# Cross-attention logits on two strips of 64 rows of the array, with the mask as a bias of the exponential

## What was changed

- Turned keys `kxT` and queries `qxT` now fill 128 rows. The rotated keys are written twice side by side, so that one turn puts them on rows 0 to 63 and on 64 to 127. The queries are turned two heads at a time: head 2u lands on rows 0 to 63, head 2u+1 on rows 64 to 127.
- Every logits matmul runs on one of the two strips of 64 rows, and the two strips write to different PSUM banks. For the exponential a key tile is two fp32 matmuls of 224 columns instead of one of 448.
- The diagonals of all tiles are added first, by four bf16 matmuls, and not after each tile. The semaphore for ScalarE rises after two tiles and after the third.
- For the maximum, the mask is added by a bf16 matmul of its own on each strip (`mask_step` holds BIG and -BIG in two rows, `mask_row` the mask and ones); the mask comes per batch row by two small DMAs from a bf16 copy in DRAM. ScalarE's conversion of the mask row goes away.
- For the exponential, the mask is a per-partition bias of the activation, from a table that is cast and turned once ahead of the loop.

```diff
+ROWS = P // 2
+GU = G // 2
+MASKED = BIG * GD ** -0.5
...
+        mask_rows = nc.dram_tensor("mask_rows", [B, S], BF16, kind="Internal").ap()
...
-        kxT = carve(R, [S])
-        qxT = carve(R, [G * T])
+        kxT = carve(P, [S])
+        qxT = carve(P, [GU * T])
         vx = carve(KP, [KT, R])
-        mask_row = carve(R, [S], U8)
+        mask_bias = carve(KP, [KT, B])
...
-        krot = carve(KP, [KT, GD])
+        krot = carve(KP, [KT, 2 * GD])
...
+        mask_row = sb("mask_row", [P, S], BF16)
+        mask_step = sb("mask_step", [P, T], BF16)
...
             def context(b):
                 sp.wait_ge(Z["pe_kv"], b)
                 sp.dma_start(ctxT, a["ctxT"][b]).then_inc(Z["ld_ctxT"], 16)
-                sp.wait_ge(Z["act_mask"], b)
+
+            def mask(b):
+                sp.wait_ge(Z["pe_xmax"], GU * b)
                 plain(sp)
-                sp.dma_start(mask_row[GD:R, :], a["mask"][b]).then_inc(Z["ld_mask"], 16)
+                for n in range(2):
+                    sp.dma_start(mask_row[ROWS * n:ROWS * n + 1, :], mask_rows[bass.ds(b, 1), :])\
+                      .then_inc(Z["ld_mask"], 16)
...
             with sp.Fori(1, BIAS_PIECE + 1) as b:
                 context(b)
                 context_rows(b + 1)
                 tokens(b + 2)
                 weights(b - 1)
+                mask(b)
...
                 for t in range(KT):
-                    mm = turn(kxT_ps[:, KP * t:KP * t + KP], krot[:, t, :], KP, GD)
+                    mm = turn(kxT_ps[:, KP * t:KP * t + KP], krot[:, t, :], KP, P)
                 mm.then_inc(Z["pe_kT"], 1)
...
-                for g in range(G):
-                    mm = turn(qxT_ps[:, g * T:(g + 1) * T], qrot[:, g * GD:(g + 1) * GD], T, GD)
+                for u in range(GU):
+                    mm = turn(qxT_ps[:, u * T:(u + 1) * T], qrot[:, u * P:(u + 1) * P], T, P)
                 mm.then_inc(Z["pe_qT"], 1)
 
             def cross_max(b, u, S_on):
                 pe.wait_ge(Z["act_qT"], b + 1)
                 pe.wait_ge(Z["act_kxT"], b + 1)
-                pe.wait_ge(Z["act_mask"], b + 1)
+                pe.wait_ge(Z["ld_mask"], 32 * (b + 1))
                 if S_on:
                     pe.wait_ge(Z["act_sexp"], KC * (b + 1) + u + 1)
                 for n in range(2):
-                    g = 2 * u + n
-                    mm = pe.matmul(U[u][0:T, n, 0:S], top(qxT[:, g * T:(g + 1) * T]), top(kxT[:, :]),
-                                   start=True, stop=True)
+                    rows = slice(ROWS * n, ROWS * n + ROWS)
+                    pe.matmul(U[u][0:T, n, 0:S], mask_step[rows, :], mask_row[rows, :], start=True, stop=False)
+                for n in range(2):
+                    rows = slice(ROWS * n, ROWS * n + ROWS)
+                    mm = pe.matmul(U[u][0:T, n, 0:S], top(qxT[rows, u * T:(u + 1) * T]), top(kxT[rows, :]),
+                                   start=False, stop=True)
                 mm.then_inc(Z["pe_xmax"], 1)
...
             def cross_exp(b):
                 pe.wait_ge(Z["pool_Dx"], b + 1)
+                for u in range(2):
+                    for n in range(2):
+                        reps = min(2, KT - 2 * u)
+                        pe.matmul(U[u][0:KP, n, 0:reps * GU * T].rearrange("p (r x) -> p r x", r=reps), ones[0:T, 0:KP],
+                                  neg_diagx[:, n * GU * T:(n + 1) * GU * T].unsqueeze(1)
+                                  .to_broadcast([T, reps, GU * T]), start=True, stop=False)
                 for t in range(KT):
-                    dst = U[t // 2][0:KP, t % 2, 0:G * T]
-                    pe.matmul(dst, kxT[:, KP * t:KP * t + KP], qxT[:, :], start=True, stop=False)
-                    mm = pe.matmul(dst, ones[0:T, 0:KP], neg_diagx, start=False, stop=True)
-                    mm.then_inc(Z["pe_xexp"], 1)
+                    for n in range(2):
+                        rows = slice(ROWS * n, ROWS * n + ROWS)
+                        at = t % 2 * GU * T
+                        mm = pe.matmul(U[t // 2][0:KP, n, at:at + GU * T], kxT[rows, KP * t:KP * t + KP], qxT[rows, :],
+                                       start=False, stop=(t > 0))
+                    if t > 0:
+                        mm.then_inc(Z["pe_xexp"], 1)
...
             x_turn(0)
+            pe.wait_ge(Z["mask_scaled"], 1)
+            for t in range(KT):
+                mm = turn(b7[0:KP, B * t:B * t + B], mask_f[:, KP * t:KP * t + KP], B, KP)
+            mm.then_inc(Z["pe_maskT"], 1)
...
                 for t in range(KT):
-                    act.wait_ge(Z["pe_xexp"], KT * b + t + 1)
-                    act.activation(probx[:, t, :], U[t // 2][0:KP, t % 2, 0:G * T], ACT.Exp,
-                                   scale=GD ** -0.5).then_inc(Z["act_xexp"], 1)
+                    act.wait_ge(Z["pe_xexp"], 2 * b + t // 2 + 1)
+                    at = t % 2 * GU * T
+                    act.activation(probx[:, t, :].rearrange("p (n x) -> p n x", n=2),
+                                   U[t // 2][0:KP, :, at:at + GU * T], ACT.Exp,
+                                   bias=mask_bias[:, t, bass.ds(b, 1)], scale=GD ** -0.5).then_inc(Z["act_xexp"], 1)
...
-                act.wait_ge(Z["pe_xexp"], KT * b)
-                copy(kxT[0:GD, :], kxT_ps).then_inc(Z["act_kxT"], 1)
-
-                act.wait_ge(Z["ld_mask"], 16 * (b + 1))
-                act.activation(kxT[GD:R, :], mask_row[GD:R, :], ACT.Copy, bias=-BIG, scale=BIG)\
-                   .then_inc(Z["act_mask"], 1)
+                act.wait_ge(Z["pe_xexp"], 2 * b)
+                copy(kxT, kxT_ps).then_inc(Z["act_kxT"], 1)
...
             act.wait_ge(Z["ones_ready"], 1)
+            act.wait_ge(Z["mask_ready"], 1)
             x_copy(0)
...
-                dve.tensor_tensor(krot[:], kra[:], krb[:], ALU.add).then_inc(Z["dve_krope"], 1)
+                dve.tensor_tensor(krot[:].rearrange("p t (n d) -> p t n d", n=2),
+                                  kra[:].unsqueeze(2).to_broadcast([KP, KT, 2, GD]),
+                                  krb[:].unsqueeze(2).to_broadcast([KP, KT, 2, GD]), ALU.add)\
+                   .then_inc(Z["dve_krope"], 1)
...
+            dve.wait_ge(Z["ld_masks"], 16)
+            dve.tensor_copy(mask_bf, mask_u8).then_inc(Z["mask_cast"], 1)
+            dve.tensor_scalar(mask_f, mask_u8, MASKED, -MASKED, ALU.mult, ALU.add).then_inc(Z["mask_scaled"], 1)
+            dve.wait_ge(Z["pe_maskT"], 1)
+            dve.tensor_copy(mask_bias.rearrange("p t b -> p (t b)"), b7[0:KP, 0:KT * B]).then_inc(Z["mask_ready"], 1)
```

More of the change, by code:

```diff
@@ L215, in decoder @@
         square = sb("square", [KP, D])[:]
+        mask_row = sb("mask_row", [P, S], BF16)
+        mask_step = sb("mask_step", [P, T], BF16)
+        mask_f = mem[0:B, 0:S]
+        mask_bf = mem[0:B, S:S + NB // 2].bitcast(BF16)[:, 0:S]
+        mask_u8 = mem[0:B, S + NB // 2:S + NB // 2 + P].bitcast(U8)[:, 0:S]
         wxq = sb("wxq", [P, KC, D])[:]
@@ L251, in decoder @@
         q_ps = b4[0:T, 0:D]
-        qxT_ps = b4[0:GD, 0:G * T]
+        qxT_ps = b4[:, 0:GU * T]
         pvxT_ps = b5[0:R, 0:G * T]
@@ L261, in decoder @@
         kv_ps = b7[0:KP, 0:KT * 2 * GD].rearrange("p (k n) -> p k n", k=KT)
-        kxT_ps = b7[0:GD, 0:S]
+        kxT_ps = b7[:, 0:S]
         x3T_ps = b7[:, 0:KC * T].rearrange("p (k t) -> p k t", k=KC)
@@ L278, in s @@
             return S_[name]
-        names = ["ld_const", "ld_w", "ld_x", "ld_ctxn", "ld_ctxT", "ld_mask", "ld_early", "ld_late", "zero_ready",
+        names = ["ld_const", "ld_w", "ld_x", "ld_ctxn", "ld_ctxT", "ld_mask", "ld_masks", "ld_early", "ld_late", "zero_ready",
                  "ones_ready", "weights_ready", "setup_dve", "setup_pe", "setup_pool", "setup_act",
@@ L289, in decoder @@
                  "pool_v1", "pool_r1", "pool_v2", "pool_r2", "pool_v3", "pool_r3", "pool_vc", "pool_rc", "pool_D",
-                 "pool_Dx", "act_mask",
+                 "pool_Dx", "mask_scaled", "pe_maskT", "mask_ready", "mask_cast", "mask_kept",
                  "gate_max", "gate_diff", "gate_cand", "gate_best", "gate_onehot", "act_gate", "pe_count", "dve_place",
@@ L316, in _ @@
             sp.dma_start(x[:, 0, :], a["x"][0]).then_inc(Z["ld_x"], 16)
+            sp.dma_start(mask_u8, a["mask"].rearrange("b o s -> (b o) s")).then_inc(Z["ld_masks"], 16)
             for dst, name in ((ropeq, "ropeq"), (ropek, "ropek"), (wxq, "wxq"), (wkv, "wkv"),
@@ L352, in _ @@
             tokens(2)
+            sp.wait_ge(Z["mask_cast"], 1)
+            sp.dma_start(mask_rows, mask_bf).then_inc(Z["mask_kept"], 16)
+            sp.wait_ge(Z["mask_kept"], 16)
+            sp.wait_ge(Z["mask_ready"], 1)
+            mask(0)
             BIAS_PIECE = BIAS_AT // PIECE
@@ L369, in _ @@
                 tokens(b + 2)
+                mask(b)
             context(B - 2)
             context_rows(B - 1)
+            mask(B - 2)
             sp.wait_ge(Z["row_dve"], x_over)
@@ L375, in _ @@
             context(B - 1)
+            mask(B - 1)
```

(18 more changed lines are left out.)

## The computation

```python
def _L0_xattn_ref(x, mem_seq, mem_mask, rms_scale, q_w, kv_w, out_w):
    NUM_HEADS, NUM_KV, HEAD_DIM, WIDTH = (4, 1, 64, 256)
    MASK_FILL = -2.3819763e+38
    xn = _rmsnorm(x, rms_scale)
    mn = _rmsnorm(mem_seq, rms_scale)
    q = jnp.einsum('BTD,NDH->BTNH', xn, q_w)
    kv = jnp.einsum('BSD,cKDH->cBSKH', mn, kv_w)
    k, v = (kv[0], kv[1])
    q = _apply_rope(q, q_pos) * HEAD_DIM ** (-0.5)
    k = _apply_rope(k, k_pos)
    q = q.reshape(B, T, NUM_KV, G, HEAD_DIM)
    logits = jnp.einsum('BTKGH,BSKH->BKGTS', q, k, preferred_element_type=jnp.float32)
    masked = jnp.where(mem_mask[:, None, None, None, :], logits, MASK_FILL)
    probs = jax.nn.softmax(masked, axis=-1).astype(x.dtype)
    enc = jnp.einsum('BKGTS,BSKH->BTKGH', probs, v).reshape(B, T, NUM_HEADS, HEAD_DIM)
    return jnp.einsum('BTNH,NHD->BTD', enc, out_w)
```

## Baseline

| | |
|---|---|
| time, median of 3 | 1069.91 us (1068.71 to 1071.03) |
| span of the profiled execution | 1070.0 us |
| busy: PE / PEld | 1004.2 us (94%) / 779.2 us (73%) |
| busy: DVE / ACT / POOL | 548.0 (51%) / 497.5 (47%) / 286.4 us (27%) |
| one round of the attention loop, by the trace | 22.8 us |

### Its profile

How to read it: one execution, slowest core, us unless ns; L and a number is a source line. 1 busy time by engine, 2 the same in 40 slices (tenths; PEclk the granted TensorE clock), 3 DMA queues, 4 the chain that set the end, 5 groups by cost and what they waited for, 6 DMA issues and landing times.

```text
span 1070.0 us, 23425 instructions
## 1 busy us (share of the span) xinstructions
PE 1004.2 (94%) x6554; PEld 779.2 (73%) x6555; DVE 548.0 (51%) x1589; ACT 497.5 (47%) x1476; POOL 286.4 (27%) x466
## 2 busy tenths in 40 slices
PE   4899999999999999999999999998639999999994
PEld 3677677777677777677777777775239999999994
DVE  3567666667666766676766666665311111111110
ACT  1345544545544545544455544454114545554451
POOL 2223323323323323323233323222101122122121
PEclk9999999999999999999999999999559999999998
DMA  4222232222232222221111111143031111111110
GB/s 132 71 67 63 64 91 69 70 76 61 65 94 63 70 76 61 75 86 50 46 52 42 59 43 50 56 156 137 17 108 46 47 56 48 50 55 45 54 51 12
DMA packets 30489, 70.45 MB, mean 66 GB/s; under 512 B 4978, under 2 KB 13697, under 8 KB 30210
## 3 DMA queue, kind: packets, MB, share of 16 engines
q1 hardware_dynamic: 23874, 53.43, 16.5%
q0 software_dynamic: 6016, 15.68, 4.6%
q10 hardware_dynamic: 576, 1.05, 0.3%
HBM read 56.72 MB, written 14.32 MB: 66 GB/s over the span
## 4 chain that ended last, share of the span: by engine, by line
PE 91%; issue 1%; DVE 1%; DMA 1%; ACT 1%; SPq 1%; POOL 0%; POOLq 0%; ACTq 0%; DVEq 0%
PE pair L685 12%; PE bank L696 11%; PE pair L501 9%; PE bank L522 9%; PE pair L510 7%; PE bank L539 7%; PE bank L407 6%; PE bank L447 5%; PE bank L416 4%; PE bank L460 3%; PE bank L557 3%; PE bank L454 2%; PE pair L474 2%; PE pair L492 2%; PE pair L502 2%; PE pair L511 2%
## 5 line engine op out<-in xcount | busy, mean ns | idle before, releaser
L728 ACT ACTIVATE arena<-bank 128x224 f32<-128x224 f32 (+5 forms) x355 | 136.1, 404 | 316.6 <-PE bank L407 94.6
L685 PEld LDWEIGHTS pair<-arena 128*128 128x128 f32 x1120 | 134.7, 197 | 6.2 <-issue 4.5
L685 PE MATMUL pair<-arena 128*128 128x128 f32 x1120 | 135.1, 280 | 3.9 <-ACT arena L728 3.9
L696 PE MATMUL bank<-mem,arena 128*128 x560 | 126.8, 379 | 0.4 <-ACT arena L922 0.4
L1312 POOL TENSOR_SCALAR_AFFINE_SELECT mem<-arena 112x896 bf16<-112x896 f32 x64 | 64.7, 1011 | 221.9 <-DVE arena L1013 194.6
L501 PE MATMUL pair<-mem,arena 128*112 128x448 f32 x256 | 119.9, 549 | 0.0
L696 PEld LDWEIGHTS bank<-mem,arena 128*128 128x128 f32 x560 | 103.7, 190 | 13.6 <-issue 0.6
L522 PE MATMUL bank<-mem,arena 112*102 112x112 f32 x1024 | 110.3, 261 | 0.2 <-DVE arena L1176 0.2
L407 PE MATMUL bank<-ident,arena 112*128 112x112 f32 (+5 forms) x704 | 92.4, 254 | 16.3 <-DVE arena L954 12.0
L922 ACT ACTIVATE arena<-pair,arena 128x128 f32<-128x128 f32 x280 | 76.0, 384 | 60.3 <-PE bank L696 58.5
L522 PEld LDWEIGHTS bank<-mem,arena 112*102 112x102 f32 x1024 | 102.7, 168 | 0.5 <-DVE arena L1176 0.4
(11 more groups left out here) (141 smaller groups left out, 1576.6 us busy)
## 6 DMA issues: line engine op xcount, KB each, us to landing
arena<-in_ctx SPq DMA_DIRECT2D x32, 375.0 KB
ctxT<-in_ctxT SPq DMA_DIRECT2D x32, 375.0 KB, 3.0
mem<-in_w SPq DMA_DIRECT2D x20, 512.0 KB, 6.4
mem<-in_w SPq DMA_DIRECT2D x2, 3072.0 KB, 12.3
arena<-sorted_x POOLq DMA_DIRECT2D x35, 129.0 KB, 2.4
arena<-sorted_x SPq DMA_DIRECT2D x35, 128.0 KB, 2.1
mem<-in_x SPq DMA_DIRECT2D x32, 112.0 KB, 5.7
sorted_x<-pad SPq DMA_DIRECT2D x5, 257.0 KB, 3.8
```

What stands on the lines that cost most here:

```text
L685: mm = pe.matmul(hT_ps[odd][:, k, :], w1_now[:, c, P * k:P * k + P], xsT[:, c, :], start=(c == 0), stop=(c == KC - 1))
L696: mm = pe.matmul(y_ps, hidT[:, k, :], w2[:, e, FC + k, :], start=False, stop=(k == FC - 1))
L728: return act.activation(dst, src, ACT.Copy)
```

## A guess before measuring

The prediction took TensorE to bound the attention loop. From 1069.9 us it took 43 us saved (1.35 us a round), added 13 us coming back and 2 us at the start: 1042 us, range 1026 to 1060.

## Measured

New time over old: 0.9945, so faster.

The changed kernel took 1064.22 us (median of 6, 1062.98 to 1066.44) against 1069.61 us for the kernel before (median of 6, 1068.71 to 1073.43): ratio 0.9945, 95% interval 0.9931 to 0.9960.

The account below looks back on a forecast made before the run.

Parts of the forecast that it names:

- What bounds the kernel: Attention loop: TensorE is the limit, its matmuls 91% of the chain of waits; work taken from it counts.
- The fp32 products side by side: Exponential's logits: 2.3 us of fp32 for three tiles; each tile streams 224 instead of 448 columns, 1.15 us saved.
- Two turns fewer: Turns on TensorE: eight take 0.86 us, 0.11 each; two fewer for the queries save 0.2 us.
- the mask products cost nothing: Cross-attention maximum: mask products double its instructions, but side by side on the strips they cost nothing.
- with changes between strips and whole array I estimate 0.4 us a round: Loop: what comes back, VectorE's delay and changes between strips and whole array together, 0.4 us a round, 13 us.
- The waits: Encoding's division to its turns: slack under 0.2 us; doubled key write delays VectorE 0.2 us, and TensorE arrives earlier.
- The start: Ahead of the loop: the mask's turn and copy cost 2 us once, resembling TensorE's 1.78 us wait there.
- The strongest way to slower: Strips run one after the other: fp32 saves nothing, maximum pays four bf16 products more; 1086 us; slower given 0.08.

## Looking back

### Why the prediction was wrong in size

**The direction was right, the size was not.** The forecast was 1042 us with 1026 to 1060; measured were 1064.22 us. It expected 1.35 us a round to go and 0.4 to come back; about 1.4 went and 1.2 came back.

**What bounds the kernel: right.** TensorE was named as the limit of the loop. Leaving out the mask products of the maximum, 0.16 us for each of two pairs a round, shortened the round by 0.31 us; the gain arrived in full.

**The fp32 products side by side: right.** The forecast halved 2.3 us. The records of the two strips start within 0.01 us of each other, and in the middle of the stage such pairs of records follow each other at 0.19 us, 1.13 us for the six of a round. Two turns fewer save another 0.23 us: with the router's turns put ahead of the encoding's, so that a wait between them is filled, the turns took 0.63 instead of 0.86 us. That the mask products cost nothing is right in this sense: a maximum of two side-by-side pairs takes 0.46 us, and the old products put on one strip of 64 rows, one after the other and without a mask product, take 0.47.

**The step that failed: "with changes between strips and whole array I estimate 0.4 us a round".** That figure covered the changes and the wait for VectorE together (0.2 us had been estimated for VectorE's delay), and its part for the changes rested on no row. Measured, 1.2 us came back. The changes alone cost 0.78 us a round, and this is the main cause of the small gain. The clean measure is a kernel with everything as before except that the maximum reads 64 rows of the array instead of 65: nothing runs side by side, no work is added, and it took 1082.6 us instead of 1070.9, 0.41 us more a round for three more changes (a router's product on 16 rows stands ahead of the first maximum in all kernels, so that going in there is no new change). The same with the fp32 products of the exponential cost 0.95 us a round for six changes, 1105.7 us in one run. Moving the two halves of the maximum of the changed kernel next to each other took one change away, with the same instructions, and gave 0.14 us a round back, 1057.8 us. In the changed kernel five changes are new: three around the maxima, by which the stages from the first maximum on are 0.23 and 0.16 us longer, and two around the exponential: 1.33 - 1.13 = 0.20 us inside it, 0.09 us between the diagonals and it (0.66 us from the first diagonal to the first strip, for the columns of three products of 0.19 us), and 0.10 us in the key-value products behind it. Each of the two groups makes 0.39 us, together 0.78 us, 25 us in 32 rounds, out of the 43 us expected.

The Trainium skill, "TensorEngine Tiling (Array Packing)", section "Key Properties", says that changing the tiling mode, unlike changing the tile, drains TensorE. The traces agree, with 0.14 to 0.16 us as the mean price of a change, and with records on the two strips that start 0.01 us or less apart. By that rule alone the forecast could have counted five changes, though not priced them; no row of the kernel before was read for that.

**The waits: the right place, the wrong reason, half the size.** The forecast read under 0.2 us of slack between the end of VectorE's division for the encoding and the turns that need it, and expected it to be lost, since the doubled write of the keys would delay VectorE by 0.2 us and TensorE would arrive earlier. The slack and the delay did not hold. In both kernels those turns start 0.15 us after the division's end, so they already hung on it before the change; and the longer write (0.56 instead of 0.36 us) fell into time in which VectorE waits for TensorE anyway, 0.94 us before and 0.66 after, with 3.04 and 3.03 us from there to the division's end. What remained was that TensorE arrives earlier, by the two turns that it no longer makes, and so the 0.2 us that these save came back as a wait of 0.21 us. The wait was foreseen, for half of the reason given. With the router's turns put ahead of the encoding's, the kernel took 1057.5 us, 0.24 us less a round. A second wait was not forecast: once the logits were done sooner, ScalarE's three exponentials had become the later arrival for the products with the values, 0.17 us a round; with the first key tile in banks of its own, so that ScalarE starts earlier, 0.15 of it was gone and the kernel took 1057.9 us.

**The start: too dear.** The mask's turn and copy ahead of the loop were put at 2 us. They moved the first projection of queries and keys from 12.04 to 12.92 us, but the next products wait for VectorE, and VectorE for the DMA of the second batch row. It could go on at 16.71 us, where it was 17.59 before, and from there on the changed kernel was not behind: its first exponential's logits of self-attention started at 21.96 us, before at 22.84. Why this DMA was there sooner was not looked into, so that the start cost nothing is in part luck.

**The account of a round:** -1.18 (fp32) -0.23 (turns) +0.78 (changes) +0.21 (wait for VectorE) +0.17 (wait for ScalarE) +0.05 (first product with the values) = -0.20 us, against -0.19 measured. The last 0.05 us was not traced to a cause. Each fix was tried alone; how far they add up was not tried.

**The strongest way to slower did not happen:** the strips run together. Had they run one after the other, the changes would have come on top of its 1086 us.

### What to carry to other kernels

Before products are put on strips of the array, count how often TensorE's queue goes from strips to the whole array and back, and put the products on strips next to each other: a stage that gains less than about 0.3 us, the price of going in and out here (two changes of 0.14 to 0.16 us), is not worth its strips. A contraction that drops from 65 to 64 rows changes the kind of tile too, and can cost time though it does less. After a gain on the limiting engine, list every wait in the round whose slack is smaller than the gain, on each of the other engines, and fill them by reordering the queue. A slack read as the time from one engine's end to the other's start is too large by the time from an end to the start that it releases, here 0.15 us; and a longer instruction delays its engine only where no idle time stands behind it.

### What the runs showed of the hardware

- A product on 64 rows between products on all rows costs TensorE 0.14 to 0.16 us for each change: about 0.1 us until the next product starts, and up to 0.1 us more between that product and the one behind it. In the kernel after, the first pair of fp32 records is followed by the next after 0.28 us and the last one by the key-value products after 0.28, where the pairs between stand 0.19 apart.
- Two fp32 products of 224 columns on the two strips take 0.38 us together (two pairs of records, 0.19 us each), half of the 0.76 us that one of 448 columns took on the whole array.
- TensorE's turns that need a result of VectorE started 0.15 us after the end of VectorE's instruction (425.19 to 425.34 in the kernel before, 421.86 to 422.01 after).
- ScalarE's exponential of 125 x 448 with a per-partition bias, read from two banks with 224 columns each, took 632 ns on average, against 543 ns without the bias and from one bank. Which of the two makes it longer was not tried. Three in a row took 1.69 us (413.97 to 415.66), so they followed each other at about 0.53 us all the same. Lines of the list by form, after and before, loop alone:

```profile
L847 ACT ACTIVATE probx<-pair,arena 125x448 f32<-125x448 f32 x72 | 40.4, 632 | 34.6 <-PE pair L545 34.6
```

```profile
L805 ACT ACTIVATE probx<-pair 125x448 f32<-125x448 f32 x72 | 39.1, 543 | 38.3 <-PE pair L511 38.3
```
